# Tail of a two-layer kernel: where the first combine weights are loaded, how many residual tiles are kept, and when stores are issued

### What does this kernel compute?

```python
slots = jnp.einsum('bnd,bnes->besd', x, dispatch)
gate = jax.nn.gelu(jnp.einsum('besd,edf->besf', slots, Wg) + bg[None, :, None, :], approximate=False)
up = jnp.einsum('besd,edf->besf', slots, Wu) + bu[None, :, None, :]
eout = jnp.einsum('besf,efo->beso', gate * up, Wd) + bd[None, :, None, :]
eout = eout.reshape(eout.shape[0], -1, eout.shape[-1])
return jnp.einsum('bns,bso->bno', combine, eout)
...
g = _silu(_L1_ffn_ref(xn, ...))
x = x + s * g
```

### Which lines change?

Three things are moved. The combine weights of the first three tiles are loaded in the main stage, behind the reload of expert outputs that follows expert 14, into the attention's exponent buffers (`eb[0:3]`, free once the last product with V is done); all later weight tiles use these buffers, with a semaphore to themselves. The residual tiles get four buffers instead of three, and the semaphores `s_cx`, and a residual load waits for the addition four tiles back. The output tiles get four buffers too, and the store of tile t - 3, instead of t - 2, is issued after the loads of tile t.

```diff
+        ct = eb[0:3]
+        ld0 = [32 * ((NT - q + 2) // 3) for q in range(3)]
+
+        def ct_load(sy, t):
+            sy.dma_start(out=ct[t % 3], in_=comb_d[t * 128:(t + 1) * 128, :]
+                         ).then_inc(s_cl[t % 3], 16)
...
+                            for b in range(2):
+                                sy.wait_ge(s_co[b], co0 + 16 * 8)
+                            for t in range(3):
+                                ct_load(sy, t)
...
-            ct = [attnout[:, i * 1024:(i + 1) * 1024] for i in range(3)]
-            x1t = [attnout[:, 4096 + i * 2048:4096 + (i + 1) * 2048].bitcast(F32)
-                   for i in range(3)]
+            x1t = [attnout[:, i * 2048:(i + 1) * 2048].bitcast(F32) for i in range(4)]
...
-                for t in range(NT + 2):
+                for t in range(NT + 3):
                     if t < NT:
-                        q = t % 3
-                        rows = slice(t * 128, (t + 1) * 128)
                         if t >= 3:
                             sy.wait_ge(s_pc, t - 2)
-                            sy.wait_ge(s_of, t - 2)
-                        sy.dma_start(out=ct[q], in_=comb_d[rows, :]).then_inc(s_cl[q], 16)
-                        sy.dma_start(out=x1t[q], in_=x1_d[rows, :]).then_inc(s_cl[q], 16)
-                    if t >= 2:
-                        u = t - 2
+                            ct_load(sy, t)
+                        if t >= 4:
+                            sy.wait_ge(s_of, t - 3)
+                        sy.dma_start(out=x1t[t % 4], in_=x1_d[t * 128:(t + 1) * 128, :]
+                                     ).then_inc(s_cx[t % 4], 16)
+                    if t >= 3:
+                        u = t - 3
                         sy.wait_ge(s_of, u + 1)
-                        sy.dma_start(out=x_out[u * 128:(u + 1) * 128, :], in_=xo[u % 3]
-                                     ).then_inc(s_x1[u % 3], 16)
+                        sy.dma_start(out=x_out[u * 128:(u + 1) * 128, :], in_=xo[u % 4]
+                                     ).then_inc(s_x1[u % 4], 16)
...
-                    tn.wait_ge(s_cl[t % 3], ld0[t % 3] + 32 * (t // 3 + 1))
+                    tn.wait_ge(s_cl[t % 3], ld0[t % 3] + 16 * (t // 3 + 1))
...
-                    v.wait_ge(s_cl[t % 3], ld0[t % 3] + 32 * (t // 3 + 1))
+                    v.wait_ge(s_cx[t % 4], xl0 + 16 * (t // 4 + 1))
```

More of the change, by code:

```diff
@@ L2006, in build_core_program @@
             block.vector(m_dve)
-        ld0 = [32 * ((NT - q + 2) // 3) for q in range(3)]
-        st0 = [16 * 4] * 3
+        st0 = [16 * 4] * 4
+        xl0 = cx0 + 16 * 4
         s_pc = sem("s_pc")
@@ L2018, in build_core_program @@
             pC = [psum(f"t_pc{i}", [128, 1024], F32, pp) for i in range(2)]
-            ct = [attnout[:, i * 1024:(i + 1) * 1024] for i in range(3)]
-            x1t = [attnout[:, 4096 + i * 2048:4096 + (i + 1) * 2048].bitcast(F32)
-                   for i in range(3)]
+            x1t = [attnout[:, i * 2048:(i + 1) * 2048].bitcast(F32) for i in range(4)]
             gt = [ring[:, i * 2048:(i + 1) * 2048].bitcast(F32) for i in range(2)]
             xo = [ring[:, 4096 + i * 2048:4096 + (i + 1) * 2048].bitcast(F32)
-                  for i in range(3)]
+                  for i in range(4)]
             def t_sp(sy):
@@ L2032, in t_sp @@
                 sy.dma_start(out=eo_b(7), in_=eout_d[896:1024, :]).then_inc(s_tb, 16)
-                for t in range(NT + 2):
+                for t in range(NT + 3):
                     if t < NT:
-                        q = t % 3
-                        rows = slice(t * 128, (t + 1) * 128)
                         if t >= 3:
                             sy.wait_ge(s_pc, t - 2)
-                            sy.wait_ge(s_of, t - 2)
-                        sy.dma_start(out=ct[q], in_=comb_d[rows, :]).then_inc(s_cl[q], 16)
-                        sy.dma_start(out=x1t[q], in_=x1_d[rows, :]).then_inc(s_cl[q], 16)
-                    if t >= 2:
-                        u = t - 2
+                            ct_load(sy, t)
[5 more added lines that the diff above has]
+                        u = t - 3
                         sy.wait_ge(s_of, u + 1)
-                        sy.dma_start(out=x_out[u * 128:(u + 1) * 128, :], in_=xo[u % 3]
-                                     ).then_inc(s_x1[u % 3], 16)
-                for b in range(3):
-                    sy.wait_ge(s_x1[b], st0[b] + 16 * ((NT - b + 2) // 3))
+                        sy.dma_start(out=x_out[u * 128:(u + 1) * 128, :], in_=xo[u % 4]
+                                     ).then_inc(s_x1[u % 4], 16)
+                for b in range(4):
+                    sy.wait_ge(s_x1[b], st0[b] + 16 * 4)
             block.sync(t_sp)
@@ L2091, in t_dve @@
                     v.wait_ge(s_sg, t + 1)
-                    if t >= 3:
-                        v.wait_ge(s_x1[t % 3], st0[t % 3] + 16 * (t // 3))
-                    v.tensor_mul(xo[t % 3], wt[t], gt[t % 2])
-                    v.wait_ge(s_cl[t % 3], ld0[t % 3] + 32 * (t // 3 + 1))
+                    if t >= 4:
+                        v.wait_ge(s_x1[t % 4], st0[t % 4] + 16 * (t // 4))
+                    v.tensor_mul(xo[t % 4], wt[t], gt[t % 2])
+                    v.wait_ge(s_cx[t % 4], xl0 + 16 * (t // 4 + 1))
                     v.drain()
-                    v.tensor_add(xo[t % 3], xo[t % 3], x1t[t % 3]).then_inc(s_of, 1)
+                    v.tensor_add(xo[t % 4], xo[t % 4], x1t[t % 4]).then_inc(s_of, 1)
             block.vector(t_dve)
```

### What does the profiler show before the change?

One profiled execution on the slowest core, in us unless ns is written; L12 is line 12 of the kernel. 1 busy time (PEld: TensorE's weight loads), 2 busy tenths in 40 slices (PEclk: granted clock), 3 DMA queues, 4 the chain that ended last, 5 costly groups with the idle time before them and its releaser, 6 DMA issues.

```text
span 3311.0 us, 47290 instructions; the slowest of 8 cores (3241.7 to 3311.0 us)
## 1 busy us (share of the span) xinstructions
PE 2599.2 (79%) x17474; PEld 1515.2 (46%) x17474; DVE 943.8 (29%) x1353; ACT 1058.6 (32%) x1268; POOL 897.3 (27%) x1135
## 2 busy tenths in 40 slices
PE   2999978988877979999911589976667777777877
PEld 2677645666655756677711244322222222222322
DVE  4213310322222211111136643332222322222224
ACT  3111112111111111111126522345456666666422
POOL 2131112554544534466422100111111111111110
PEclk9999989999988989999955799987788878888989
DMA  9998794959998698949789843589999998899986
GB/s 201 231 174 135 133 192 147 181 94 180 159 161 154 113 130 158 178 78 134 98 261 311 159 85 83 113 163 196 183 194 186 193 186 173 172 181 196 184 190 226
DMA packets 221151, 551.70 MB, mean 167 GB/s; under 512 B 72145, under 2 KB 86257, under 8 KB 219522
## 3 DMA queue, kind: packets, MB, share of 16 engines
q0 software_dynamic: 160768, 392.78, 70.2%
q1 hardware_dynamic: 60162, 155.90, 14.2%
HBM read 1162.69 MB, written 134.75 MB: 392 GB/s over the span
## 4 chain that ended last, share of the span: by engine, by line
PE 56%; DMA 25%; ACT 6%; issue 4%; DVE 4%; DVEq 2%; another core or an unknown queue 1%; SPq 1%; ACTq 1%; POOL 1%; POOLq 0%
PE pG L670 11%; PE pU L670 10%; DMA w_e<-wpk,gidx 10%; PE pY L686 10%; DMA ring<-w_in 7%; PE m_pa L1717 4%; PE m_pgu L1786 3%; DMA ring<-s_d 2%; PE m_pe L1817 2%; PE m_pa L1705 2%; PE m_pav L1761 2%; PE m_pa L1738 2%; PE s_psl L1483 2%; ACT L49 2%; PE d_pl L1411 2%
## 5 line engine op out<-in xcount | busy, mean ns | idle before, releaser
L876 POOL DMA_INDIRECT w_e<-wpk,gidx x552 | 553.9, 1003 | 654.3 <-PE pU L670 393.1
L702 ACT ACTIVATE sl<-pG 128x512 bf16<-128x512 f32 x248 | 148.1, 597 | 1107.5 <-PE pG L670 943.8
L686 PE MATMUL pY<-w_e,hb 128*128 128x512 bf16 x1984 | 470.7, 380 | 9.1 <-DVE hb L710 5.2
L670 PE MATMUL pG<-xT,w_e 128*128 128x256 bf16 x2944 | 379.9, 286 | 106.6 <-DMA w_e<-wpk,gidx 103.5
L710 DVE TENSOR_TENSOR hb<-sl,pU 128x512 bf16<-128x512 bf16 x248 | 170.3, 687 | 1017.9 <-PE pU L670 920.3
L1611 POOL DMA_DIRECT2D ring<-w_in x308 | 163.3, 537 | 938.2 <-PE m_pe L1817 495.3
L670 PEld LDWEIGHTS pG<-xT,w_e 128*128 128x128 bf16 x2944 | 297.9, 102 | 192.9 <-issue 118.0
L670 PE MATMUL pU<-xT,w_e 128*128 128x256 bf16 x2944 | 362.9, 278 | 0.0
L1875 ACT ACTIVATE zoneB<-m_pa 128x1024 bf16<-128x1024 f32 (+1 forms) x320 | 276.5, 896 | 236.4 <-PE m_pa L1738 235.1
L670 PEld LDWEIGHTS pU<-xT,w_e 128*128 128x128 bf16 x2944 | 294.7, 100 | 40.7
L686 PEld LDWEIGHTS pY<-w_e,hb 128*128 128x128 bf16 x1984 | 194.0, 98 | 193.3 <-issue 12.8
(11 more groups left out here) (246 smaller groups left out, 2796.2 us busy)
## 6 DMA issues: line engine op xcount, KB each, us to landing
ring<-w_in POOLq DMA_DIRECT2D x308, 512.0 KB, 13.2
w1p_d<-w_in POOLq DMA_DIRECT2D x76, 512.0 KB
ring<-w1p_d POOLq DMA_DIRECT2D x76, 512.0 KB, 11.6
ys_d<-yo SPq DMA_DIRECT2D x46, 512.0 KB
w_e<-wps POOLq DMA_DIRECT2D x24, 512.0 KB
xs_d<-zrow SPq DMA_DIRECT2D x1, 11776.0 KB, 40.8
xg<-xs_d SPq DMA_DIRECT2D x23, 512.0 KB
w_e<-wpk,gidx POOLq DMA_INDIRECT x552
```

Of the source, the lines that this page charges most:

```text
L670: ins = tn.matmul(pb[st % 2][:, i2 * TT:(i2 + 1) * TT], w_e[:, a:a + 128], rhs(u, k), start=(k == 0), stop=(k == NCH - 1))
L686: ins = tn.matmul(pY[tt][:, nn * 512:(nn + 1) * 512], hb[(u * 8 + c) % 3][:, k2 * TT + tt * 128: k2 * TT + tt * 128 + 128], w_e[:, w0 + k2 ...
L702: s.activation(sl[g % 2][:], pG[st % 2][:], ACT.Silu).then_inc(s_as, 1)
L876: g.indirect_dma_start(out=w_e[:, c * CKW + i * 2048:c * CKW + (i + 1) * 2048], out_offset=None, in_=wpk_in, in_offset=bass.IndirectOffset ...
```

### How fast was the old version?

| | us |
|---|---|
| median of 3 runs | 3341.5 |
| lowest and highest | 3307.38, 3470.52 |
| the profiled execution | 3312.59 |
| span of its slowest core (2) | 3311.0 |
| spans of all cores | 3241.7 to 3311.0 |
| PE busy | 2599.2 (79%) |
| ACT busy | 1058.6 (32%) |
| DVE busy | 943.8 (29%) |
| mean granted clock, core 2 | 0.890 |

### Did it help?

Run time went down by 0.93%.

| | before | after |
|---|---|---|
| median of 18 runs, us | 3383.8 | 3296.82 |
| lowest, us | 3301.29 | 3273.79 |
| profiled execution, us | 3312.59 | 3303.08 |
| spans of the cores, us | 3241.7 to 3311.0 | 3232.8 to 3301.5 |

The ratio of after to before is 0.9907, with a 95% interval of 0.9864 to 0.995: the kernel became faster, by 0.5 to 1.4%. The ratio leaves out the runs in which the cores of a die ran at a lower clock and took longer, and since more of those before were of this kind, the two medians lie further apart than the ratio says.

The account below looks back on a forecast made before the run. The prediction took TensorE in the tail to be held up by transfers. About 7 us at the head and 10 us in the pacing made 17 us less, with 1 or 2 us perhaps given back; likeliest 3320 us, range 3286 to 3345.

Parts of the forecast that it names:

- The head: Tail, ahead of the first silu: first product starts as the eviction ends, stops only for the reload; about 7 us less.
- The pacing: Tail, later products: weights asked for some 4 us earlier, so about 10 us of 15.6 us of waits go.
- The floor of 4.0 us a tile: Tail transfers: 1.31 MB a tile at an estimated 328 GB/s takes 4.0 us, against 3.61 us of products.
- The clock: Tail products: a denser tail might meet a lower granted clock; eight such tiles add 23 us; no separate chance given.
- The cost of the early loads: Main stage: three early loads, 0.79 MB, meet the expert weights and may give back 1 or 2 us.
- the scatter of the medians: Whole kernel: the medians before scatter more than the forecast gain of 0.5%.

Follow-up runs that it names:

- a second kernel of the same order: Kernel before's order of issues kept, with early weight loads added and the product waiting for its weights only; first to last silu 69.0 us, whole 3317.2 us.

### Why was the prediction right in its direction and place, and too small in its size?

**The main cause.** The tail, from the eviction of the last expert's output to the end, fell from 94.2 to 71.2 us (medians of 8 cores). Some 15.3 us of the 23.0 came from the pace of the 16 tiles, 71.8 to 56.5 us between the first and the last silu, and 7.4 us from the time ahead of the first silu, 15.2 to 7.8 us. The pace came from SyncE's order of issues. Before, each tile's weights were asked for only after SyncE had passed the addition of the tile three back. With everything changed but the stores, which were put back one tile, so that their wait stood ahead of the weights again, the pace fell back to 67.4 us, and to 69.0 us in a second kernel of the same order: 10.9 to 12.5 of the 15.3 us. The other way round, with everything changed but the product's wait, so that it still waited for its residual as before, the pace was 59.7 us. The wait taken off the weights pays only when the store's wait behind it moves too.

**The head: 7 us forecast, 7.4 us measured.** The prediction had the first product start at the eviction and stop once, for the reload of the last expert output. It did: it waited 1.3 us for the eviction and 1.0 us for the reload on core 2. The prediction gave this to the early loads. The runs show that it takes two things: with the early loads alone, the product still waiting for its residual, the head was 14.2 us; with the separate wait alone, 13.6 us; with both and the old order of issues, 7.6 us.

**The pacing: 10 us forecast, 15.3 us measured; this is the step that failed.** The prediction had the right cause, 15.6 us of waits between the later products, but it left 5 or 6 us of them standing, because a tile's 1.31 MB would need 4.0 us of full queues against 3.61 us of product, and it took the products as they were. On core 2 only 2.7 us of such waits were left, so 12.9 us went instead of about 10 us. Another 5.6 us stood in no term of the sum: a wait of 1.4 us for ScalarE went too, and the products took 4.2 us less. Together these are the 18.5 us of that core (73.9 to 55.4 us). Over the 8 cores, TensorE's idle time between the first and the last silu fell from 16.8 to 3.8 us and its busy time from 55.5 to 52.7 us (medians).

The floor of 4.0 us a tile was too high mostly in its bytes. The rate was near: an estimate of 328 GB/s, and 336 GB/s measured on core 2 from the first to the last silu. But all 15 tiles were charged with 1.31 MB, while three weight tiles, the first residuals and the last stores move outside the stretch: of the 20.63 MB of this tail 18.61 MB fell to the 55.4 us, 1.24 MB and 3.7 us a tile. Worked out from these figures, the bytes make 3.2 us of the difference to 15 tiles of 4.0 us, and the rate 1.3 us. The part of the Trainium skill's page HBM Reference, Specifications (TRN2), that gives each core of a pair about 358 GB/s when both stream is in keeping with this: the cores read here moved 335 to 348 GB/s in long stretches beside a busy neighbour. By that figure a tile of 1.31 MB would take 3.66 us, as an estimate.

**The clock: a threat forecast, a small gain measured.** The prediction's way to a slower end was that a denser tail would meet the lower clock, as the last product before did (6.53 us instead of 3.61 us). The trace shows the reverse. That product came after TensorE had stood still for 3.44 us, and the denser tail kept the full clock. Before, core 2, the wait and then the clock by stretch (the third figure from the end):

```profile
3297.43 3.57 PE L2064 MATMUL t_pc<-vbuf,zoneA 128*128 128x512 bf16 x8 [3.44 <-DMA zoneA<-x_d]
...
3290.00:3294.00 4.00, 3.61 (x16) 1.49 (x16) 2.62 (x3) 1.08 (x1) 0.00 (x0) 1.00 0.68 221
3294.00:3297.40 3.40, 0.00 (x0) 0.01 (x1) 1.90 (x2) 1.11 (x1) 0.00 (x0) 0.87 0.69 281
3297.40:3304.00 6.60, 6.51 (x16) 2.19 (x16) 0.55 (x1) 0.00 (x0) 0.00 (x0) 0.55 0.20 81
```

After, the last products of that core ran at 1.00, and the last one alone gave back 2.9 us (6.53 us against 3.6). It was not the only one: between the first and the last silu six of the eight cores had a granted clock of 0.93 to 0.98 before, and all eight had 1.00 after. With the stores put back, seven of the eight fell to 0.93 to 0.97 again, and the busy time of TensorE there rose from 52.7 to 55.3 us. So the order of issues brought most of the 2.8 us of busy time too, by way of the clock. The Trainium skill's page TensorE: Matmul & The Clock Gate, part 1, The HAM clock gate, has it that the clock is low when TensorE has been idle and high when it is busy, 1.2 or 2.4 GHz, and the trace agrees: 6.53 us for 16 matmuls at a granted clock of 0.55 are nearly all at the lower level, 3.61 us at 1.00 at the higher.

**The cost of the early loads: 1 or 2 us forecast, not visible.** From the last product with V to the last eviction the cores took 45.1 us before, 45.6 us after, and 45.3 us with the early loads taken out. On core 2 the early loads were issued in this stretch (at 3185.50, with the eviction at 3225.38), and the last unit of expert weights landed in 14.01 us, against 13.91 us before:

```profile
3185.50 3.74 SPq L1538 DMA_DIRECT2D zoneB<-comb_d  x3
```

**The whole.** 17 us were forecast and 23.0 us are shown in the tail. The ratio of 0.9907 (0.9864 to 0.995) is 17 to 45 us of 3311.0; the prediction held that the scatter of the medians would cover a gain of this size, and the interval does not include 1. The likeliest time of 3320 us was itself lower than the terms give: 17 us less 1 or 2 us, taken from 3341.5 us, is about 3326 us. That the median of 3296.82 us lies in the range of 3286 to 3345 us says little for the sum: it is 44.7 us under the 3341.5 us that the prediction started from, and the tail shows 23.0 us of them. That starting point was a median of three runs, from 3307.38 to 3470.52 us. What the ratio's middle has beyond the tail's 23.0 us, some 8 us, was found in no stretch and is within its interval.

### What carries over to other kernels?

When one engine issues loads and stores in one order, a store's wait for its result is also a wait for every load behind it: write out, for each load, which past result the queue has passed when it is asked for. Divide the time from that result to the landing and on to the next such result by the tiles between them; where this loop is longer than the product and the transfers of a tile, it sets the pace (here 13.55 us for three tiles, 4.5 us each, with the stores put back, against 3.5 us of product and 3.7 us of transfers). A load moved early gains little while its user waits for a second load that was not moved (1.0 us of the head's 7.4 us here), and a ceiling in bytes per tile holds only for the bytes that move within the stretch in question.

### What did the runs show of the hardware?

The DMA engines carried 335 to 348 GB/s per core at a share of 0.97 to 0.99, on cores 1, 2, 4 and 5 of the kernel after with their neighbour at work, and 321 GB/s at 1.00 on core 2 of the kernel whose product waits for its residual too. Core 0, which reached its tail as core 1 ended its own, had 360 GB/s and the quickest pacing of all, 52.9 us:

```profile
3242.00:3270.00 28.00, 27.25 (x125) 12.24 (x126) 18.90 (x16) 8.78 (x8) 0.00 (x0) 1.00 0.99 360
```

Core 0 was the quickest of the eight again in the two other runs in which core 1 ended within the first quarter of core 0's stretch from the first to the last silu: 53.0 us with the early loads taken out, 63.1 us with the stores put back. That the idle neighbour is the reason is still only argued; no run changed that alone. The full queues made each load slower, a residual 7.1 us instead of 5.5 us and weights 6.2 us instead of 4.3 us from issue to landing (medians, core 2), and the tail was still 26.4 us shorter on that core, 96.1 to 69.7 us: landing times by themselves did not tell which order was the better one.

Before, then after:

```profile
zoneA<-x_d SPq DMA_DIRECT2D x16, 512.0 KB, 5.5
...
zoneA<-comb_d SPq DMA_DIRECT2D x16, 256.0 KB, 4.3
```

```profile
zoneA<-x_d SPq DMA_DIRECT2D x16, 512.0 KB, 7.1
...
zoneB<-comb_d SPq DMA_DIRECT2D x13, 256.0 KB, 6.2
```
